# Graph network, last pass: 3 of 16 gathered tiles taken from an on-chip table by TensorE

**Profile.** The page is one execution under the profiler, slowest core; times in us unless marked ns, Lnnn a source line. Parts: engine busy times, 40 slices in busy tenths (PEclk is TensorE's granted clock), DMA queues, the critical chain, the costliest instruction groups (busy, mean ns, idle before and its releaser), DMA issues. The chain is left out here.

```text
span 17176.3 us, 269115 instructions
## 1 busy us (share of the span) xinstructions
PE 12448.1 (72%) x65806; PEld 9267.9 (54%) x65806; DVE 9673.0 (56%) x19803; ACT 6589.2 (38%) x19555; POOL 12332.6 (72%) x12947
## 2 busy tenths in 40 slices
PE   5777777765689998998879999999973434434436
PEld 3555555554566666666656666766653333333333
DVE  7554444443566666666566666666654444444444
ACT  0222222222366666666556666666641111111110
POOL 2777777777677777777667777777747777777773
PEclk7555555555577767767767677677665555555555
DMA  1222222222233333333423233233242222222223
GB/s 44 80 84 86 87 86 87 85 87 84 59 59 77 76 59 77 77 59 77 73 48 63 54 62 63 53 63 63 53 58 64 74 64 74 74 64 74 74 64 44
DMA packets 1974493, 1181.77 MB, mean 69 GB/s; under 512 B 1666470, under 2 KB 1838968, under 8 KB 1967544
## 3 DMA queue, kind: packets, MB, share of 16 engines
q0 software_dynamic: 465072, 544.69, 15.3%
q1 hardware_dynamic: 1509292, 635.52, 15.3%
HBM read 787.19 MB, written 391.74 MB: 69 GB/s over the span
## 5 line engine op out<-in xcount | busy, mean ns | idle before, releaser
L1041 POOL DMA_INDIRECT xs_c<-table,at_c x6464 | 6101.0, 944 | 2137.5 <-issue 1864.9
L1118 PE MATMUL ps<-w_part_c,hid_c 97*128 97x320 bf16 x19392 | 4278.6, 392 | 574.3 <-DVE prod_c L1166 562.7
L1375 POOL DMA_INDIRECT ys<-table,at x3232 | 3071.2, 950 | 1141.7 <-issue 881.9
L642 POOL DMA_INDIRECT rec_sorted<-rec,to x3125 | 3032.4, 970 | 1045.3 <-issue 945.7
L1166 DVE TENSOR_TENSOR prod_c<-ps,xs_c 128x640 f32<-128x640 f32 x3232 | 2529.8, 820 | 1605.5 <-DMA xs_c<-table,at_c 1109.1
L1118 PEld LDWEIGHTS ps<-w_part_c,hid_c 97*128 97x128 bf16 x19392 | 2329.3, 125 | 1973.0 <-DVE prod_c L1166 637.6
L1418 PE MATMUL ps<-msg,owns 128*128 128x16 f32 x6464 | 1468.7, 368 | 2393.2 <-ACT sums_sb L1402 2351.5
L1418 PEld LDWEIGHTS ps<-msg,owns 128*128 128x128 f32 x6464 | 1400.6, 320 | 2477.3 <-ACT sums_sb L1402 1252.7
L1174 DVE TENSOR_REDUCE msg_c<-prod_c 128x40 f32<-128x640 f32 (+1 forms) x3232 | 2481.3, 810 | 0.0
L1130 PEld LDWEIGHTS ps<-msg_c,owns_c 128*128 128x128 f32 x12928 | 2193.3, 251 | 456.2 <-DVE msg_c L1181 227.2
L1130 PE MATMUL ps<-msg_c,owns_c 128*128 128x29 f32 (+1 forms) x12928 | 2125.1, 307 | 196.2 <-DVE msg_c L1181 129.5
(11 more groups left out here) (233 smaller groups left out, 10964.7 us busy)
## 6 DMA issues: line engine op xcount, KB each, us to landing
recs_c<-rec_sorted SPq DMA_DIRECT2D x1616, 170.0 KB
xs_c<-table,at_c POOLq DMA_INDIRECT x6464
in<-in_ea SPq DMA_DIRECT2D x125, 600.0 KB
ys<-table,at POOLq DMA_INDIRECT x3232
rec_sorted<-rec,to POOLq DMA_INDIRECT x3125
part<-sums SPq DMA_DIRECT2D x48, 1024.0 KB, 5.1
sums<-sums_c SPq DMA_DIRECT2D x808, 58.0 KB
part<-sums SPq DMA_DIRECT2D x48, 928.0 KB
```

The source lines that it names most:

```text
L642: nc.gpsimd.indirect_dma_start(out=rec_rows, out_offset=bass.IndirectOffsetOnAxis(ap=to[:, s, k:k + 1], axis=0), in_=rec[:, s, k, :], in_o ...
L1041: nc.gpsimd.indirect_dma_start(out=xs[:, slot, t, :], out_offset=None, in_=tab_d, in_offset=bass.IndirectOffsetOnAxis(ap=at[:, slot, t:t + ...
L1118: last = nc.tensor.matmul(ps[:, 2 + t, 0:320], hid[:, n[1] % 2, t, part // 2, :], w_part[:, part, :], start=(part == 0), stop=(part == 2))
L1375: nc.gpsimd.indirect_dma_start(out=ys[:, slot, t, :], out_offset=None, in_=tab_d, in_offset=bass.IndirectOffsetOnAxis(ap=at[:, slot, t:t + ...
```

**Starting point.**

| | us |
|---|---|
| time, median of 3 | 17177.77 |
| the profiled execution's own time | 17178.02 |
| its span in the profile | 17176.3 |
| GpSimd busy in the span | 12332.6 (72%) |
| TensorE busy | 12448.1 (72%) |
| VectorE busy | 9673.0 (56%) |
| ScalarE busy | 6589.2 (38%) |
| first and last gather of the last pass start at | 12880.5 and 16955.1 |

**Computes.**

```python
h = jnp.maximum(_layernorm(x), 0.0)
row, col = src, dst
x_j = h[col]                                             # 400,000 rows of 16 floats
m = jnp.einsum('ei,ej,ijh->eh', x_j, edge_attr_8, W_msg_tp) * norm_msg_tp
m = silu(m) @ W_msg_lin * norm_lin
agg = segment_sum(m, row, 12500)
u = silu(jnp.einsum('ni,nh,ihk->nk', h, agg, W_upd_tp) * norm_upd_tp)
x = x + (h + u @ W_upd_lin * norm_lin)
```

**Patch.** Of every 16 tiles (four groups) the last tile of the first three groups is no longer gathered. The table of h (12,500 rows of 16 floats) lies on the chip as 125 partitions of 100 buckets, in ten sets of ten. For the three tiles together TensorE spreads a code of each edge over the partitions, VectorE compares it with ten columns (ten fp32 one-hots of 125 x 384), and TensorE multiplies each by its set of the table, ten fp32 matmuls with 160 columns for each tile. VectorE picks the right one of ten columns, and multiplies the row with weights that TensorE has made from the 8 edge attributes. The code is worked out on VectorE in the first stage (13 small operations for each of 125 steps), and the record has two more fields. The `owns` one-hots of the last pass move from VectorE to ScalarE (a square and a relu), and the ring grows from 4 to 8 groups. The stage over the nodes before the pass also writes h to DRAM.

```diff
-CMP = 13
+CMP = 15
+C_CODE, C_COL, SETS = 13, 14, 10
 # first stage, VectorE, once for each of 125 steps
+def codes(st, s):
+    floor_of(v(2), small[:, :, C_DST], LOCAL)          # 5 linked operations
+    link(...)                                          # dst - 125 * bucket
+    floor_of(v(4), v(2), SETS)                         # 5 linked operations
+    link(...)                                          # C_COL
+    link(...)                                          # C_CODE
...
 # nodes_1
+sp.dma_start(h_d.rearrange("(b l) f -> b l f", l=L), sh.h_sb[:, :, :]).then_inc(h_out, 16)
...
 # pass_2
+RING2 = Ring(8)
+OFF = 3
+mask = sbp("mask", [LOCAL, SETS, W], F32)              # W = 3 * 128, one buffer
+codes = sbp("codes", [LOCAL, W], FP16)
+tab = sbp("tab_h", [LOCAL, B * NS], F32)
+ps_rows = ps[:, 2, 0:OFF * WIDE]                       # WIDE = 160, one buffer
+ps_w = ps[:, 3:5, :].rearrange("p b e -> p (b e)")[:, 0:OFF * 256]
+sp.dma_start(tab[:, :].rearrange("l (b f) -> l b f", f=NS), h_d.rearrange("(b l) f -> l b f", l=LOCAL))
...
 # GpSimd: 3 gathers for slots 0 to 2 of four, 4 for slot 3, five groups ahead
-for t in range(GROUP):
+for t in range(tiles(slot)):
     nc.gpsimd.indirect_dma_start(out=ys[:, slot, t, :], ...)
...
 # ScalarE
+if n[1] % 4 == 0 and exists(n, 4, G):
+    for j in range(OFF):
+        nc.scalar.activation(diag[:, j, :], sh.ident[:, :], ACT.Copy, scale=comp[..., C_CODE])
+if n[1] % 4 == 1 and exists(n, 3, G):
+    nc.scalar.activation(codes[:, :], ps_codes, ACT.Copy)
+    nc.scalar.activation(ea_t[:, :], ps_ea, ACT.Copy)
+for t in range(GROUP):
+    nc.scalar.activation(away[:, n[1] % 2, t, :], sh.iota_p[:, :], ACT.Square, bias=comp[..., C_NLO])
+nc.scalar.activation(owns[:, n[1] % 2], away[:, n[1] % 2], ACT.Relu, bias=1.0, scale=-1.0)
...
 # TensorE
+def rows(n, ahead, j):
+    if j == 0:
+        pe.wait_ge(mask_ready, batch(n, ahead) + 1)
+        if exists(n, ahead - 4, G):
+            pe.wait_ge(picked_ready, batch(n, ahead - 4) + 1)
+    for k in range(SETS):
+        last = nc.tensor.matmul(ps_rows[:, j * WIDE:(j + 1) * WIDE], mask[:, k, j * P:(j + 1) * P],
+                                tab[:, k * WIDE:(k + 1) * WIDE], start=(k == 0), stop=(k == SETS - 1))
+    if j == OFF - 1:
+        last.then_inc(rows_on_pe, 1)
 def step(n):
+    if n[1] % 4 == 0 and exists(n, 4, G):              # codes, transposes of the attributes
+        ...
+    if n[1] % 4 == 1 and exists(n, 3, G):
+        for j in range(OFF):
+            nc.tensor.matmul(ps_w[:, j * 256:(j + 1) * 256], ea_t[:, j * P:(j + 1) * P], w_sb[:, :], ...)
+    if n[1] % 4 == 2 and exists(n, 2, G):
+        rows(n, 2, 0)
+    if n[1] % 4 == 3 and exists(n, 1, G):
+        rows(n, 1, 1)
     ...                                                # the messages of group n - 1, as before
+    if n[1] % 4 == 3 and exists(n, 1, G):
+        rows(n, 1, 2)
...
 # VectorE
+def weighted(n):
+    ...                                                # col_is
+    dve.wait_ge(rows_on_pe, done)
+    nc.vector.tensor_tensor(picked, ps_rows, col_is, ALU.mult)        # 128 x 480
+    nc.vector.tensor_reduce(x_off, picked, AX.X, ALU.add)             # 480 -> 48
+    dve.wait_ge(w_on_pe, done)
+    nc.vector.tensor_tensor(prod_off, ps_w, x_off, ALU.mult)          # 128 x 768
+    nc.vector.tensor_reduce(pre[:, slots, GROUP - 1, :], prod_off, AX.X, ALU.add)
 def step(n):
+    if n[1] % 4 == 0 and exists(n, 0, G):
+        weighted(n)
     ...                                                # product and reduction of 3 or 4 tiles
-    for t in range(GROUP):
-        nc.vector.tensor_scalar(owns[:, half, t, :], sh.iota_n[:, :], comp[..., C_NLO], None, ALU.is_equal)
+    if n[1] % 4 == 1 and exists(n, 3, G):
+        dve.wait_ge(codes_ready, batch(n, 3) + 1)
+        if exists(n, -1, G):
+            dve.wait_ge(rows_on_pe, batch(n, -1) + 1)
+        for k in range(SETS):
+            nc.vector.tensor_scalar(mask[:, k, :], codes[:, :], set_code[:, k:k + 1], None, ALU.is_equal)
```

More of the change, by code:

```diff
@@ L26 @@
 SMALL = 72
-CMP = 13
-C_EA8, C_RHAT, C_NLO, C_DST = 0, 8, 11, 12
+CMP = 15
+C_EA8, C_RHAT, C_NLO, C_DST, C_CODE, C_COL = 0, 8, 11, 12, 13, 14
+SETS = 10
 READ = SMALL + CMP
@@ L35 @@
 T0 = NS + 3 * NV
[L40 to L93, removed]
@@ new lines, with __init__, moved, exists @@
+class Ring:
+    def __init__(self, size):
+        self.size = size
+    def moved(self, n, by):
+        body, slot = n
+        return body + (slot + by) // self.size, (slot + by) % self.size
+    def exists(self, n, by, groups):
+        body, slot = self.moved(n, by)
+        return not isinstance(body, int) or 0 <= body * self.size + slot < groups
+    def index(self, n, by=0):
+        body, slot = self.moved(n, by)
+        return body * self.size + slot
+    def count(self, n, by=0, per=1, start=0):
+        return self.index(n, by) * per + per + start
+    def used(self, n, by=0, each=16):
+        return self.moved(n, by)[0] * each + each
+    def walk(self, eng, step, groups, hook=None, slot_of_hook=0, slices=0):
+        bodies, chunk = groups // self.size, P // self.size
+        starts = [chunk * (c + 1) + -(-8 // self.size) for c in range(groups // P)] if hook else []
+        def body(b, c=None):
+            for slot in range(self.size):
+                step((b, slot))
+                if c is not None and slot == slot_of_hook:
+                    hook(c, b - starts[c])
+        def loop(a, b, c=None):
+            b = min(b, bodies - 2)
+            if a < b:
+                with eng.Fori(a, b) as i:
+                    body(i, c)
+        for b in range(-2, 2):
+            body(b)
+        done = 2
+        for c, a in enumerate(starts):
+            loop(done, a)
+            loop(a, a + slices, c)
+            done = a + slices
+        loop(done, bodies)
+        for b in range(bodies - 2, bodies + 2):
+            body(b, next((c for c, a in enumerate(starts) if a <= b < a + slices), None))
@@ L96, with gnn @@
+RING4 = Ring(RING)
+moved, exists, index, count, used, walk = (RING4.moved, RING4.exists, RING4.index, RING4.count, RING4.used,
+                                           RING4.walk)
 class Kept:
     pass
-def gnn(nc, x, src, dst, ea3, ea48, ea8, w1, b1, w2_0, w2_1, rows, w_msg, w_lin_t, w_upd, w_out, out):
+def gnn(nc, x, src, dst, ea3, ea48, ea8, w1, b1, w2_0, w2_1, rows, w_msg, w_ea, w_lin_t, w_upd, w_out, out):
     N, E = x.shape[0], src.shape[0]
@@ L739, in _, with link, floor_of @@
                             position(0, 2 * i + s, s)
+                    def codes(st, s):
+                        small = rec[:, s, :, SMALL:SMALL + CMP]
+                        v = lambda k: code[:, k, :]
+                        done = 13 * st
+                        ops = [0]
+                        def link(ins):
+                            ops[0] += 1
+                            ins.then_inc(code_link, 1)
+                            dve.wait_ge(code_link, done + ops[0])
+                        def floor_of(out, value, over):
+                            link(nc.vector.tensor_scalar(v(0), value, 0.5, 1.0 / over, ALU.add, ALU.mult))
+                            link(nc.vector.tensor_copy(code_i[:, :], v(0)))
+                            link(nc.vector.tensor_copy(out, code_i[:, :]))
+                            link(nc.vector.tensor_tensor(v(1), out, v(0), ALU.is_gt))
+                            link(nc.vector.tensor_tensor(out, out, v(1), ALU.subtract))
+                        floor_of(v(2), small[:, :, C_DST], LOCAL)
+                        link(nc.vector.scalar_tensor_tensor(out=v(3), in0=v(2), scalar=-float(LOCAL),
+                                                            in1=small[:, :, C_DST], op0=ALU.mult, op1=ALU.add))
+                        floor_of(v(4), v(2), SETS)
+                        link(nc.vector.scalar_tensor_tensor(out=small[:, :, C_COL], in0=v(4), scalar=-float(SETS),
+                                                            in1=v(2), op0=ALU.mult, op1=ALU.add))
+                        link(nc.vector.scalar_tensor_tensor(out=small[:, :, C_CODE], in0=v(4), scalar=float(P),
+                                                            in1=v(3), op0=ALU.mult, op1=ALU.add))
                     def step(pair, s, n, within):
@@ L802, in sync @@
         def sync(sp, c, s):
-            for k in range(RING):
-                sp.wait_ge(sums_out[k], 16 * (P // RING) * (c + 1))
+            for k in range(ring):
+                sp.wait_ge(sums_out[k], 16 * (P // ring) * (c + 1))
             sp.wait_ge(added, c * slices + s + 1)
@@ L1319, in _, with pass_2 @@
                 nc.vector.tensor_copy(h_t[:, k % 2, :], ps[0:NB * NS, 1 + k % 2, 0:B]).then_inc(h_t_ready, 1)
-def pass_2(nc, sh, tab_d, sum_d, totals):
-    G, ps = sh.G, sh.ps
+RING2 = Ring(8)
+OFF = 3
+def pass_2(nc, sh, tab_d, h_d, w_ea, sum_d, totals):
+    moved, exists, index, count, used = RING2.moved, RING2.exists, RING2.index, RING2.count, RING2.used
```

(174 more changed lines are left out.)

70 lines of the change are left out of this document (37 added, 33 removed).

**After the run.** Slower: a run takes 1.8% more time than it did.

The changed kernel takes 17489.29 us (median of 4 runs, 17487.11 to 17489.54) against 17178.82 us: a ratio of 1.0181, with an interval of 1.0168 to 1.0194. That is 310 us slower; the forecast was 18,080.

A forecast was written before the change was run, and what follows sets the result against it. GpSimd bounded the last pass before; after, a VectorE-TensorE loop near 24.5 us would: 202 loops are 4,950 us, 870 more, plus some 30 us for the table's load, giving 18,080 us, range 17,300 to 18,900.

The forecast's parts named there:

- GpSimd bounds the last pass; 13 gathers need 16.4 us: Last pass: 16 tiles of gathers take GpSimd 20.2 us, the pass about 4,080 us; 13 gathers alone would need 16.4 us.
- VectorE and TensorE take turns: Last pass: one-hots, rows and picked result have one buffer each, so the engines alternate in a loop of 20 to 29.5 us.
- VectorE's turn is about 10 us: Last pass, per 16 tiles: four operations 3.3 us, products and reductions 2.2, ten compares about 4, waits 0.5; together 10 us.
- A TensorE as busy as this gets a clock near 0.7, so its turn is 14.3 us: Last pass, row matmuls: clock about 0.7, from stretches granted 0.50 to 0.71; 14.3 us of rows, a loop near 24.5 us.
- The price of a row instruction: Last pass, TensorE's row matmuls: 60 instructions, each taken as 0.26 us in a slow stretch and 0.14 us in a fast one.
- The address arithmetic hides behind the scatters: First stage: the added address arithmetic was to hide behind that stage's scatters; no added time was forecast.
- The table's load: Loading the table of h onto the chip was forecast to add some 30 us.
- The strongest way to the other side: Last pass: fast TensorE clock through the rows, compares 0.25 us, loop 18.5 us, time 16,840 us; chance of faster 0.12.

**Why the direction was right and the size wrong.**

The main cause of the 310 us: in the last pass the GpSimd gathers are no longer what sets the pace. VectorE's turn (picking the finished rows, then comparing for the next one-hots, 9.0 us) and TensorE's turn (from the last one-hot to the finished rows, 12.3 us) follow each other in a loop of 21.3 us for 16 tiles, where 16 gathers took 20.2 us. 202 loops are 224 us more. That the gathers taken away were worth having is shown: with the table path left out of the pass the kernel took 16,522 us (0.960 of the kernel before), and 13 gathers 16.4 us a batch.

- "GpSimd bounds the last pass; 13 gathers need 16.4 us": right, measured as 16.4.
- "VectorE and TensorE take turns": right. With five of the ten compares left out the loop fell by 1.13 us and TensorE's wait for them, over the pass, from 208 to 3 us. With the weight matmuls left out, which lie beside VectorE's turn, the time stayed (ratio 1.0165 for 1.0181). TensorE's total work is therefore not the bound. TensorE's turn counts in full: with short matmuls put into its gaps the rows and messages took 1.06 us less, the rows started 0.85 us later, and the loop fell by 0.20 us. What was missed is a second chain inside VectorE's turn (picking, ScalarE's steps, the first messages) that ends about 1 us earlier: the compares count only down to it. That a second buffer would let the turns overlap was not shown: with two buffers of one-hots and the compares moved ahead of the picking the kernel took 18,394 us (1.069 of the kernel before): VectorE then stood 9.5 us in each batch for the codes, and TensorE's work took 20.8 us a batch instead of 17.4.
- "VectorE's turn is about 10 us": 9.0. The ten compares take 3.4 us, not 4; picking and weighting 3.4 us, about as forecast.
- "A TensorE as busy as this gets a clock near 0.7, so its turn is 14.3 us": this is the term that failed. The turn took 12.3 us, at a granted clock of 0.83. In the trace the clock was 0.50 at the end of VectorE's turn, where TensorE waited, and 1.00 for two thirds of the rows; it was 0.81 over the pass. The price of a row instruction at either level, 0.26 and 0.14 us, was nearly right (0.285 and 0.148).

The 0.7 was read from 10 us stretches of another stage, the second convolution pass. The two that were used had 0.50 and 0.71; the same view has others at 0.84, with TensorE as busy:

```profile
8000.00:8010.00 10.00, 8.78 (x64) 6.29 (x63) 6.68 (x12) 6.48 (x18) 7.55 (x9) 0.84 0.42 80
```

Why TensorE's turn was granted more than that pass is open in part. The waits ahead of the rows count, since the rows of a batch took 9.9 us instead of 10.9 with short matmuls in these waits. But the stretch from 8030 to 8040 us in the convolution pass was at 0.50 with TensorE busy for 10.00 of its 10 us, so waits alone do not tell the level. The Trainium skill, "TensorE: Matmul & The Clock Gate", part 1, says that the throttled state is the default and that activity releases it; the traces agree in part, with 0.50 behind the waits and 1.00 behind unbroken rows, but 0.50 also in that busy stretch.

- The two sizes together: a loop of 21.3 us instead of 24.5, 202 x 3.2 = 650 us (2.0 us are TensorE's turn, 1.0 VectorE's, and 0.2 came from writing 24.5 for 24.3). The pass rose by 224 us instead of 870.
- "The address arithmetic hides behind the scatters": wrong at both ends of the first stage, for the first 19 of 125 steps and the last few, where scatters wait for VectorE. The first stage became 55 us longer; with two copies in place of the 13 operations 49 of them came back (53 by the measured time). The table's load and the start of the pass cost 17 us, for 30 forecast, and the end of the pass 12 us, which the sum did not have.
- "The strongest way to the other side": the rows did not hold the fast clock throughout, and a compare takes 0.34 us, not 0.25; neither half of it came. Its 16,840 us also left out the 30 us for the load of the table.

**What to carry to other kernels.**

When work moves from the engine that bounds to two others, count the buffers between those two: with one buffer their times add (here 9.0 and 12.3 us), and the sum stands against the time of the engine that was relieved (20.2 us). A wait taken from the middle of such a loop is worth only the distance to the next chain (here 1.1 of 1.7 us), and moving it in program order can put an engine behind a later producer (4.3 us a loop worse here). A TensorE stage is priced at the clock levels of its own stretches, as a range from one level to the other where no trace has them, and not at the mean clock of another stage (here 0.7 taken and 0.83 granted).

**What the runs showed of the hardware.**

In the changed kernel TensorE fell to 0.50 in VectorE's turn, although none of its waits there, in the batch from 15018 us on, was longer than 2.2 us. With short matmuls put into these gaps, waits of 0.55 and 0.95 us were left, and the next messages still took 1.89 us for 0.96 at the high clock. Where the waits were spread over the batch, the same work took 20.8 us instead of 17.4. In the convolution pass of the kernel before, TensorE was at 0.50 also in a stretch of 10 us in which it was busy throughout.

A gather takes GpSimd 0.94 us as a rule. In the changed kernel 170 of the 2,626 gathers of the last pass took 2.6 us. Each of them was issued 1.3 to 1.4 us before the end of VectorE's compares and ended 1.28 us behind it, as at 15025.70 (to 15028.34, the compares ending at 15027.06). Being issued during the compares is not enough: the other 11 gathers issued there took 1.0 to 1.1 us, and in the run with two buffers 221 were, and none took over 1.30. With half of the compares only 9 were, and none took over 1.05. The Trainium skill, "SBUF — State Buffer", section "SBUF: two separate sides", says that a VectorE operation in a two-port mode and GpSimd lock each other out of a shared port; the trace agrees in that all long gathers lie in the compares, but not in the short ones beside them, and no run here isolates the port. The long gathers did not set the time, since the products, which alone use them, did not wait.
